# Linear attention applied: the router's products lag one group, TensorE takes the context two groups ahead first

## What was changed

TensorE's loop runs `context(g + 2)` and then `route(g - 1)`, where it ran `route(g)` behind `context(g + 2)`; the two routes that are left run at the end. ScalarE's copy of the turned tile of group g - 1 moves behind the normalisation of x of group g, and that normalisation waits for h2 of group g - 1, since it writes the buffer that h2 is made from. The code of VectorE, GpSimd and SyncE in this stage is as it was. In a later stage two semaphores that count ScalarE's high parts become one, with the same instructions around them.

```diff
@@ -672,24 +672,31 @@
                 def normalise(w, g, src):
 
                     act.wait_ge(rstd_ready[w], g + 1)
+                    if w == 1 and g >= 1:
+                        act.wait_ge(h2_ready, g)
                     for s in range(G):
                         nc.scalar.activation(xn[:, w, s, :], src(s), ACT.Identity, bias=shift[:, w, s:s + 1],
                                              scale=std[:, w, s:s + 1]).then_inc(xn_ready[w], 1)
+
+                def turned(g):
+                    act.wait_ge(hT_done, g + 2)
+                    nc.scalar.copy(h2T[:], hT_ps[:]).then_inc(hT_ready, 1)
 
                 def group(g):
                     ahead = g + 1 < NG
                     deviation(1, g)
                     normalise(1, g, lambda s: k.x[:, g * G + s, :])
+                    if g >= 1:
+                        turned(g - 1)
                     if ahead:
                         deviation(0, g + 1)
                         normalise(0, g + 1, lambda s: y[:, (g + 1) % 2, s, :])
-                    act.wait_ge(hT_done, g + 2)
-                    nc.scalar.copy(h2T[:], hT_ps[:]).then_inc(hT_ready, 1)
 
                 deviation(0, 0)
                 normalise(0, 0, lambda s: y[:, 0, s, :])
                 for g in range(NG):
                     group(g)
+                turned(NG - 1)
 
             @block.tensor
             def _(pe):
@@ -729,11 +736,14 @@
 
                 context(0)
                 context(1)
-                for g in range(0, NG - 2):
-                    context(g + 2)
-                    route(g)
-                route(NG - 2)
+                for g in range(NG):
+
+                    if g + 2 < NG:
+                        context(g + 2)
+                    if g >= 1:
+                        route(g - 1)
                 route(NG - 1)
+
 
 
 
@@ -1140,7 +1150,7 @@
         hT_done, hT_ready, first_ready = sem("c_hT"), sem("c_hTr"), sem("c_first")
         qk_done, v_done, v_read, rot_ready, T_done = sem("c_qk"), sem("c_v"), sem("c_vr"), sem("c_rot"), sem("c_T")
         hi_ready, low_ready, parts_out = sem("c_hi"), sem("c_low"), sem("c_po")
-        kept_ready, more_ready, dhi_ready, dlow_ready, dparts_out = sem("c_kept"), sem("c_more"), sem("c_dhi"), sem("c_dlow"), sem("c_dpo")
+        kept_ready, more_ready, dlow_ready, dparts_out = sem("c_kept"), sem("c_more"), sem("c_dlow"), sem("c_dpo")
 
         with nc.Block() as block:
             @block.sync
@@ -1254,11 +1264,11 @@
                     for c in range(2 * DC):
                         if g % GB == 2 and c >= DC:
                             dve.wait_ge(kept_ready, (g // GB) * DC + c - DC + 1)
-                        dve.wait_ge(hi_ready, g * 2 * DC + c + 1)
+                        dve.wait_ge(hi_ready, g * 2 * DC + g // GB + c + 1)
                         V.scalar_tensor_tensor(parts[:, c, 1, :], T_ps[:, c, :], 0.25 if c < DC else 1.0, parts[:, c, 0, :].bitcast(F32),
                                                ALU.mult, ALU.subtract).then_inc(low_ready, 1)
                     if g % GB == 3:
-                        dve.wait_ge(dhi_ready, g // GB + 1)
+                        dve.wait_ge(hi_ready, (g + 1) * 2 * DC + g // GB + 1)
                         V.tensor_tensor(dparts[:, :, 1, :], more[:], dparts[:, :, 0, :].bitcast(F32), ALU.subtract).then_inc(dlow_ready, 1)
 
                 ask(0, 0)
@@ -1329,7 +1339,7 @@
                     if g % GB == 3:
                         if g >= GB:
                             act.wait_ge(dparts_out, 16 * DC * (g // GB))
-                        nc.scalar.copy(dparts[:, :, 0, :], more[:]).then_inc(dhi_ready, 1)
+                        nc.scalar.copy(dparts[:, :, 0, :], more[:]).then_inc(hi_ready, 1)
 
                 def group(i, u, ahead):
                     g = i * 2 + u
```

## What the kernel has to compute

```python
out = (ctx / denom).reshape(B, N, C)             # ctx = q . kv, denom = max(q . k_sum, eps)
y = out + x                                      # x here is h, the normalised input
attn = (y - mean(y)) / sqrt(var(y) + eps) * gamma + beta
x = x + ga * attn
h = layernorm(x) * (1 + cb) + sb                 # h2, stored for the experts
logits_BSE = jnp.einsum('BSD,DE->BSE', h, router_kernel_DE)    # D = 256, E = 8
```

## Where the time went without the edit

| | before |
|---|---|
| time, median of 3 runs | 2747.94 us (2745.38 to 2748.08) |
| profiled execution | 2745.34 us, span 2743.4 us |
| mean granted TensorE clock | 0.918 |
| busy, PE / DVE / ACT / POOL | 83% / 71% / 56% / 18% |
| the stage of the change | about 146 to 310 us of the span |
| granted clock there | 0.50 in nearly all of it |

### Its profile

How to read it: one execution, slowest core, us unless ns; L and a number is a source line. 1 busy time by engine, 2 the same in 40 slices (tenths; PEclk the granted TensorE clock), 3 DMA queues, 4 the chain that set the end, 5 groups by cost and what they waited for, 6 DMA issues and landing times. The chain is left out here.

```text
span 2743.4 us, 35295 instructions
## 1 busy us (share of the span) xinstructions
PE 2285.4 (83%) x12082; PEld 1163.7 (42%) x12082; DVE 1942.1 (71%) x4485; ACT 1523.3 (56%) x2014; POOL 497.4 (18%) x476
## 2 busy tenths in 40 slices
PE   5945589999946647999999999999999999678886
PEld 2635556666633422333333333333333333245554
DVE  4557733333328948888888888888888886389895
ACT  2313211111113212888888888888888888555552
POOL 0024221111134210000000000000000000177775
PEclk8965589999979975999999999999999999899998
DMA  7622211111133353233233323323332330277775
GB/s 238 208 89 92 62 31 46 45 46 45 46 108 119 132 135 49 32 60 61 43 50 61 55 38 61 61 44 49 61 58 36 60 62 12 73 223 221 247 233 173
DMA packets 126138, 244.43 MB, mean 89 GB/s; under 512 B 28902, under 2 KB 69350, under 8 KB 119562
## 3 DMA queue, kind: packets, MB, share of 16 engines
q1 hardware_dynamic: 88682, 147.77, 24.0%
q0 software_dynamic: 27056, 85.09, 10.7%
q10 hardware_dynamic: 10224, 9.31, 1.0%
HBM read 187.67 MB, written 53.37 MB: 88 GB/s over the span
## 5 line engine op out<-in xcount | busy, mean ns | idle before, releaser
L1612 DVE TENSOR_REDUCE t_peak<-t_mx_ps 128x2 f32<-128x1024 f32 (+1 forms) x896 | 936.6, 1069 | 191.4 <-PE t_mx_ps L1709 181.0
L1672 ACT ACTIVATE t_p<-t_sT_ps 128x1024 f32<-128x1024 f32 x1024 | 991.7, 1022 | 122.0 <-PE t_sT_ps L1734 121.9
L1709 PE MATMUL t_mx_ps<-t_k,t_q 48*128 48x512 f32 x1792 | 503.5, 442 | 87.3 <-DVE t_peak L1612 87.3
L1745 PE MATMUL t_pv_ps<-t_p,t_v 128*32 128x512 f32 x4096 | 546.4, 605 | 0.7 <-ACT t_p L1672 0.6
L1734 PE MATMUL t_sT_ps<-t_q,t_k 50*128 50x512 f32 x2048 | 485.7, 440 | 9.3 <-DMA t_q<-t_negT 4.2
L1734 PEld LDWEIGHTS t_sT_ps<-t_q,t_k 50*128 50x128 f32 x2048 | 204.9, 185 | 346.5 <-ACT t_p L1672 281.5
L1709 PEld LDWEIGHTS t_mx_ps<-t_k,t_q 48*128 48x128 f32 x1792 | 220.7, 189 | 303.5 <-DVE t_peak L1612 233.8
L1909 POOL DMA_INDIRECT p_Y<-in_L_table_dram,p_sl x256 | 257.8, 1007 | 224.5 <-DVE p_sl L1994 147.7
L1583 POOL COPY t_v<-v 128x256 f32<-128x256 f32 x32 | 12.7, 400 | 1206.8 <-PE t_pv_ps L1745 1206.8
L1075 DVE TENSOR_TENSOR e_fuse<-e_u_ps,e_silu 128x512 f32<-128x512 f32 x71 | 49.1, 692 | 203.9 <-PE e_u_ps L1009 203.9
L1680 ACT ACTIVATE t_gain<-t_sT_ps 128x1024 f32<-128x1024 f32 x128 | 131.0, 1023 | 101.5 <-PE t_sT_ps L1709 101.5
(11 more groups left out here) (225 smaller groups left out, 2573.2 us busy)
## 6 DMA issues: line engine op xcount, KB each, us to landing
t_q<-qk_dram SPq DMA_DIRECT2D x192, 128.0 KB, 4.9
t_k<-qk_dram SPq DMA_DIRECT2D x192, 128.0 KB, 7.7
qk_dram<-c_parts SPq DMA_DIRECT2D x32, 512.0 KB, 3.8
ys_dram<-e_y ACTq DMA_DIRECT2D x71, 128.0 KB, 1.7
od_dram<-t_o SPq DMA_DIRECT2D x128, 64.0 KB
od<-od_dram SPq DMA_DIRECT2D x16, 512.0 KB, 6.0
t_kd<-kd_dram SPq DMA_DIRECT2D x192, 32.0 KB, 7.7
x_res<-in_L_attn_x_dram SPq DMA_DIRECT2D x1, 4096.0 KB, 20.9
```

The costliest lines, as they stand in the source:

```text
L1612: nc.vector.reduce_max(peak[:, w, at:at + count], mx_ps[:, 0:2, :] if count == 2 else mx_ps[:, 2:3, :], AX.X).then_inc(mx_read, 1)
L1672: nc.scalar.activation(probs[:, kt % 2, hf * 1024:(hf + 1) * 1024].rearrange("p (j n) -> p j n", n=512), sT_ps[:, slot], ACT.Exp).then_inc ...
L1709: return nc.tensor.matmul(to, q[half:half + ROWS, u, m * P:(m + 1) * P], keys[half:half + ROWS, u], start=True, stop=True)
L1745: mm = nc.tensor.matmul(pv_ps[j * VW:(j + 1) * VW, :], v[:, u, kt, :], probs[:, kt % 2, j * 512:(j + 1) * 512], start=(kt == 0), stop=(kt ...
```

## Forecast, written ahead of the run

The prediction took a middle group as bound by one closed loop over all engines; 17 us for groups 1 to 5 plus 9.8 us for groups 6 and 7 gave +27 us, so 2775 us, range 2769 to 2780 us.

## On the chip

Change in run time: +0.94%.

The changed kernel took 2772.11 us, the median of four runs (2769.75 to 2775.84), beside 2746.66 us for the kernel before (2745.21 to 2748.08). The ratio is 1.0094 with a 95% interval of 1.0076 to 1.0111: 25.5 us slower by the medians.

The account below looks back on a forecast made before the run.

Parts of the forecast that it names:

- one group is a closed loop over all engines, with the context behind the router products: Middle group: h2 2.34 us, turning about 2, copy 1.01, products 3.58, then context 3.97; VectorE waits 2.02 us for the context.
- the context moves up by 1.5 us only, held by the load of qT: TensorE: qT load, issued behind the store of h2, lands about 4.5 us later; context gains 1.5 us per group, not 6.6.
- the scale waits 4.9 us for copy, products and the copy of the logits: VectorE: scale waits for ScalarE's copy (1.01), router products (3.58), logits copy with handovers (about 0.3): 4.9 us later.
- The 0.3 us for the copy of the logits and its handovers: VectorE's copy of the previous group's logits plus handovers, about 0.3 us of the scale's 4.9 us delay.
- groups 1 to 5 pay the difference and groups 6 and 7 the whole: Groups 1 to 5 grow by 4.9 - 1.5 = 3.4 us each, 17 us; groups 6 and 7 by 4.9 each, 9.8 together.
- the wait comes from ScalarE's copy standing behind the normalisation: ScalarE: copy for group g - 1's logits stands behind group g's normalisation of x, so VectorE's scale waits, 4.9 us later.
- the tail of the last route keeps its length: End of the changed stage: the last route's own tail keeps its length, adding nothing to the sum.
- later stages only shift: Stages after the changed one: they only shift in time, with no term in the sum.
- the joined semaphore adds nothing: Later stage: joining the two semaphores adds no instruction and no wait.
- The strongest way to the other side: Logits' wait hides behind other VectorE work, 1.5 us gain stays in five groups: about 2740 us; faster by over 0.2%: 0.03.

## Afterwards

### Why the prediction was right

The prediction was 2775 us in a range of 2769 to 2780; the kernel took 2772.1 us, where it took 2746.7 before. The main cause is that VectorE waits for the router's logits of the previous group before it may scale the present one: 4.95 us in each of six groups and 6.67 us in the seventh, which puts the scale 4.6 us later in all seven. With VectorE's copy of the logits moved behind the scale (and the y deviation or last shift that follows it), and nothing else, the changed kernel took 2742.3 us, below the 2745.7 us of the kernel before in the same runs, and the stage fell from 188.3 to 157.5 us.

- **That one group is a closed loop over all engines, with the context behind the router products.** Right: before, a middle group took 17.40 us, and VectorE sat idle 2.0 us for the context in each.
- **That the context moves up by 1.5 us only, held by the load of qT.** Right. The load lands 4.5 us after its issue, as before, and from the start of GpSimd's h2 to VectorE's denominators it took 12.91 us before and 11.45 us on the mean of five groups after: 1.46 us gained. (The prediction read the start of the old context as 230.4, where the row says 230.48; its 1.5 us would be 1.6 by that row.) With SyncE's load of qT issued ahead of the store of h2, a group fell by 0.7 us more and then stood at VectorE's own statistics. So the early context had about 2.1 us to give in all.
- **That the scale waits 4.9 us for copy, products and the copy of the logits.** The mechanism was right, the term a little too large. The scale started 4.67 us after the end of the normalisation, where it started 0.04 us after it before: 4.63 us. The copy (0.99) and the products (3.58) were as read. The 0.3 us for the copy of the logits and its handovers was the part mis-sized: those took 0.2 us, and ScalarE's copy of the turned tile starts 0.1 us before the last normalisation is through, so 0.1 us was left.
- **That groups 1 to 5 pay the difference and groups 6 and 7 the whole.** Right: 3.18 us each against the 3.4 forecast, and 4.63 us each against 4.9. Together 15.9 + 9.3 = 25.2 us against 27, and the stage grew by 25.0 us.
- **That the wait comes from ScalarE's copy standing behind the normalisation.** Right: with TensorE's new order and ScalarE's old one the kernel took 2743.7 us and the stage 162.3 us. The copy then runs ahead of the normalisation, and the products beside it. Part of that gain came with a faster TensorE clock, which nobody had forecast: the products took 2.5 us in a middle group and ended 0.1 us before the normalisation. At the 3.58 us that they took in the changed kernel they would have held the scale up by about 1.0 us, by my estimate 5 us in five groups, a fifth of the 25 us. ScalarE's new wait for h2 has no part in it, since in the changed kernel each normalisation of x started when VectorE's shift was ready.
- **That the tail of the last route keeps its length.** Right: from the last shift to the next stage it took 8.4 us before and after.
- **That later stages only shift, and that the joined semaphore adds nothing.** It agrees with the medians, which moved by 25.5 us. The two profiled executions are 30.6 us apart in span, 5.6 us more than the stage. Of these, 2.5 us lie in the last stage, from its first gather from the table to the end (353.8 us before, 356.3 after), whose code is the same; the kernel with TensorE's new order alone took 357.8 us there. Another 1.8 us lie in the part with the joined semaphore, from ScalarE's mix to the next load of q: 209.4 and 207.9 us in the two kernels without it, 208.9, 211.1 and 211.2 in the three with it. So no cost of it is shown, and one of up to about 2 us is not excluded. The rest is spread over the other stages. Single executions of the kernel before spread over 7 us (2742.2 to 2749.5).

ScalarE and VectorE run what they are given in the order of the program; the Trainium skill says so in "PSUM — Partial Sum Buffer", section "Engine vs sequencer instructions", where it calls these queues strict FIFO. The trace agrees: VectorE's scale, whose input was complete at 222.23, stood until 226.90 behind the copy of the logits. The strongest way to the other side, that this wait would hide behind other work of VectorE and leave about 2740 us, did not come about, since in the program nothing was left between the y statistics and the logits that VectorE could do; with the logits moved, the kernel took 2742.3 us, 2 us from that number, though the gain on the kernel before was 3.4 us and not the 7.5 us that it counts on.

### What to carry to other kernels

When one engine's work is moved back by a group, look at every engine that takes its result: a consumer left at its old place in program order turns slack into a wait, here of 4.95 us or more in seven groups. Either side could be mended, the producer's copy ahead of the normalisation or the consumer behind the scale, and with either in place the cost was gone (stages of 162.3 and 157.5 us against 163.3 before). The consumer is the better of the two here: with it moved the products took 2.7 to 3.6 us and never held up the scale, while with the copy moved they ended only 0.1 us before the normalisation. And judge a wait by the loop it is in: TensorE's new wait of about 9 us per group for a DMA was worth 0.7 us when it was taken away, and VectorE's 4.95 us were worth about 4.6.

### What the runs showed of the hardware

TensorE's clock. Before, its mean granted clock from 186 to 310 us was 0.51, that is 1.2 GHz nearly throughout: in each middle group the turning took 1.97 us, 1.1 us of idle time followed, and then the products (3.58 us) and the context (3.97 us) ran without a gap, with about 7 us of idle time behind them. In the changed kernel the turning follows the 4.0 us of the context without a gap. There the clock rose: the mean granted clock over the turning was 0.74 to 0.85 in the first three of the five groups, and the turning took 1.14 to 1.35 us in the five. Then 3.0 to 3.2 us of idle time followed, and the products ran at 0.50 again, in 3.58 us. These are a turning and the products behind it in the changed kernel (PEclk is third from the end):

```profile
218.80:220.10 1.30, 1.30 (x10) 1.11 (x8) 0.96 (x5) 0.04 (x1) 0.00 (x0) 0.77 0.02 6
223.20:226.70 3.50, 3.50 (x16) 3.46 (x16) 0.00 (x0) 0.12 (x1) 0.00 (x0) 0.50 0.00 0
```

With TensorE's new order alone, ScalarE's copy came at once, and only 1.1 us of idle time lay between turning and products. The turning ran at up to 0.98 (2.4 GHz is 1.00) and took 1.04 us in four of five groups; the products had a mean granted clock of 0.80 and 0.73 in the first two, and took 1.95 to 2.75 us in the five. I had expected 18.8 us for a group of that kernel, with 3.58 us of products, and it took 17.2; the shorter products make up about 1.0 us of the difference. The Trainium skill says in "TensorE: Matmul & The Clock Gate", section "What's actually happening", that a gate passes a share of the clock's pulses that depends on how busy the engine has lately been. The trace agrees in so far as the clock rose only behind work, up to 0.98 in the turning right behind the context, and was 0.50 again after 3.0 us of idle time. But unbroken busy time alone does not tell it: in a middle group of the kernel before, products and context ran back to back for 7.4 us and stayed at 0.50 to their end. These are their rows:

```profile
209.66:213.02 3.36, 3.36 (x16) 3.36 (x17) 3.33 (x2) 0.00 (x0) 2.48 (x1) 0.50 0.35 129
213.09:217.06 3.97, 3.97 (x17) 3.65 (x17) 1.91 (x9) 0.30 (x1) 0.00 (x0) 0.50 0.40 132
```

Why the clock rose behind the context of 4.0 us in one kernel and not within the 7.4 us in the other, no run separates. In the changed kernel the faster turning bought nothing, as it hid behind the normalisation.
